# Padded x filled by DMAs, and GpSimd in VectorE's place for the y sum and half of each segment product, in a fused state-space, attention and expert kernel

**Trace summary.** How to read it: one execution, slowest core, us unless ns; L and a number is a source line. 1 busy time by engine, 2 the same in 40 slices (tenths; PEclk the granted TensorE clock), 3 DMA queues, 4 the chain that set the end, 5 groups by cost and what they waited for, 6 DMA issues and landing times.

```text
span 282.6 us, 6763 instructions; the slowest of 8 cores (278.9 to 282.6 us)
## 1 busy us (share of the span) xinstructions
PE 230.0 (81%) x2576; PEld 149.6 (53%) x2576; DVE 217.3 (77%) x557; ACT 171.2 (61%) x310; POOL 70.6 (25%) x120
## 2 busy tenths in 40 slices
PE   1739787879795986886763899999999889999993
PEld 1525574467555643553330444444444438889993
DVE  1299787999997899689899787988889523568554
ACT  3435724828872776297810579898888694636210
POOL 9000536650962488920000120101010100000000
PEclk9995869987997799899675699999999999999999
DMA  4842701001000363403423760000000000000000
GB/s 108 235 122 57 126 2 17 2 0 14 3 3 0 69 145 86 114 3 84 115 70 95 211 279 3 2 0 2 2 0 2 2 1 3 0 2 0 19 2 19
DMA packets 26644, 14.29 MB, mean 51 GB/s; under 512 B 13332, under 2 KB 25236, under 8 KB 26228
## 3 DMA queue, kind: packets, MB, share of 16 engines
q1 hardware_dynamic: 26612, 13.86, 19.2%
HBM read 11.04 MB, written 3.60 MB: 52 GB/s over the span
## 4 chain that ended last, share of the span: by engine, by line
PE 42%; issue 17%; POOL 17%; DVE 10%; ACT 6%; DMA 4%; SPq 3%; POOLq 0%; DVEq 0%; ACTq 0%
PE bank L1532 10%; PE bank L1545 9%; POOL x_pad L661 8%; PE bank L1515 5%; POOL x_to L671 5%; PE bank L1561 5%; DVE row_max L1729 4%; PE bank L1465 4%; DMA w_modT<-in_wmod 2%; DVE row_max L1733 2%; POOL x_ds L666 2%; POOL x_dt L654 2%; ACT over L1601 1%; PE bank L1473 1%; DVE over L1721 1%
## 5 line engine op out<-in xcount | busy, mean ns | idle before, releaser
L1647 ACT ACTIVATE seg_mix<-bank 128x1024 f32<-128x1024 f32 x64 | 62.3, 1025 | 21.3 <-PE bank L1515 20.9
L1733 DVE TENSOR_REDUCE row_max<-bank 128x1 f32<-128x512 f32 (+1 forms) x72 | 45.9, 683 | 5.5 <-PE bank L1465 5.3
L1532 PE MATMUL bank<-seg_mix,v 128*32 128x256 f32 x512 | 34.2, 385 | 0.0
L1465 PE MATMUL bank<-k,q 64*128 64x256 bf16 (+1 forms) x128 | 26.0, 370 | 5.0 <-DVE row_max L1729 3.8
L1515 PE MATMUL bank<-q,k 64*128 64x256 bf16 x256 | 27.9, 277 | 0.9 <-ACT seg_mix L1647 0.9
L661 POOL TENSOR_TENSOR x_pad<-rows,dt 32x256 f32<-32x256 f32 x32 | 25.0, 782 | 2.0
L1674 POOL CAST max_rows<-neg_max 128x8 bf16<-128x8 f32 x8 | 1.7, 218 | 91.2 <-DVE neg_max L1741 91.2
L1632 ACT ACTIVATE seg_rhs<-bank 128x512 f32<-128x512 f32 x16 | 9.6, 597 | 23.5 <-PE bank L1545 23.4
L1791 DVE TENSOR_TENSOR seg_rhs<-seg_rhs,bank 128x512 f32<-128x512 f32 x16 | 11.0, 687 | 15.1 <-ACT seg_rhs L1632 13.8
L805 DVE SCALAR_TENSOR_TENSOR conv<-pre,conv_w,conv 128x256 f32<-128x256 f32 x48 | 21.0, 494 | 0.0
L1532 PEld LDWEIGHTS bank<-seg_mix,v 128*32 128x32 f32 x512 | 13.4, 109 | 12.9 <-issue 5.4
(11 more groups left out here) (212 smaller groups left out, 507.0 us busy)
## 6 DMA issues: line engine op xcount, KB each, us to landing
k<-k_stack SPq DMA_DIRECT2D x3, 512.0 KB, 4.7
q<-q_stack SPq DMA_DIRECT2D x4, 256.0 KB, 4.6
x_pad<-in_w_T SPq DMA_DIRECT2D x1, 1024.0 KB, 8.2
xc<-in_w_T SPq DMA_DIRECT2D x1, 1024.0 KB, 11.4
x_to<-in_w_T SPq DMA_DIRECT2D x1, 1024.0 KB, 13.4
seg_rhs<-in_neg_delta SPq DMA_DIRECT2D x4, 192.0 KB
k_stack<-qk_part SPq DMA_DIRECT2D x4, 192.0 KB, 2.2
x_all<-in_u_own SPq DMA_DIRECT2D x1, 512.0 KB, 5.9
```

What stands on the lines that cost most here:

```text
L1465: last = MM(bank[:, bank_of[entry] + beside, i * (end - begin):(i + 1) * (end - begin)], q[half_rows(odd), pair, queries(of, slice(t * P, ...
L1532: last = MM(bank[32 * h:32 * h + 32, 6, 0:COLS], v_pad[:, kt, u % QUADS * HEADS + h, :], probs[:, n % RING, slot_of(h), :], start=(kt == 0 ...
L1647: A(probs[:, n % RING, :, :].rearrange("p h s -> p (h s)"), bank[:, 2 * (n % 2):2 * (n % 2) + 2, :].rearrange("p k s -> p (k s)"), ACT.Exp ...
L1733: V.tensor_reduce(row_max[:, of, r, t * HEADS + heads.start:t * HEADS + heads.stop:heads.step], frm.rearrange("p (h s) -> p h s", h=len(he ...
```

**Starting point.**

- time, median of 3 runs: 284.98 us (284.97 to 285.70)
- the profiled execution: 284.4 us, span 282.6 us on the slowest core
- PE busy: 230.0 us (81%)
- DVE busy: 217.3 us (77%)
- ACT busy: 171.2 us (61%)
- POOL busy: 70.6 us (25%)
- chain that ended last, by engine: PE 42%, issue 17%, POOL 17%, DVE 10%, ACT 6%, DMA 4%

**Reference program.**

```python
x = L0_attn_u                                    # (4, 1024, 128)
h = _layernorm(x) * (1 + ca) + sa
x = x + ga * state_space(h)
h = _layernorm(x) * (1 + cb) + sb
x = x + gb * attention_and_experts(h)

# state_space: 32 heads of 8 channels, a state of 128, chunks
dt = softplus(zxbcdt[..., -NHEADS:] + dt_bias);  A = -exp(A_log)
x, Bm, Cm = split(silu(conv4(xBC)))
X, A = x * dt[..., None], A * dt
A_cs = cumsum(A);  L = exp(_segsum(A))           # per head, lower triangle
Y_diag = einsum('bclhn,bcshn,bhcls,bcshp->bclhp', C, B, L, X)
states = einsum('bclhn,bhcl,bclhp->bchpn', B, decay_states, X)
Y_off  = einsum('bclhn,bchpn,bhcl->bclhp', C, states, exp(A_cs))
y = layernorm(Y_diag + Y_off) * ln_w * silu(z) @ out_proj_w.T
# attention_and_experts: 16 heads of 8, softmax; then 8 experts of 256, the top 2 of them weighted
```

**Change tried.**

`x_pad` is laid out as four copies of a row of 256 channels, each with only its own block's 32 partitions filled. Four DMAs for each tile copy `x_dt` into it, issued by SyncE, in place of GpSimd's four products. GpSimd makes the second half of each tile's `mix` and the sum `y_off + y_in`, both VectorE's before. The diagonal matmul reads its `x_pad` columns in four strided pieces. All tables of places are new, for every engine, and also `LATER_AT`, `O_AT` and `HALF_AT` of the attention strips; most places of the state-space part lie 1 to 8 lower.

```diff
+    xpad_landed = [sem(f"xpad_landed{k}") for k in range(2)]
+    mix_ready = [sem(f"mix_ready{f}") for f in range(2)]
...
+        def pad_inputs(i):                       # on SyncE
+            if i == 0:
+                sp.wait_ge(pads_zeroed, 1)
+            sp.wait_ge(xdt_ready, i + 1)
+            wait(sp, ydiag_ready, 2 * (i - 1))
+            for k in range(NB):
+                own = slice(k * BL, (k + 1) * BL)
+                sp.dma_start(x_pad[own, i % 2, k, :], x_dt[own, i % 2, :]).then_inc(xpad_landed[i % 2], 16)
...
         def inputs_of_tile(i):                   # on GpSimd
...
+            wait(pool, xpad_landed[s], 16 * NB * (i // 2))
             POOL.tensor_tensor(as_heads(x_dt[:, s, :]), x_rows, spread(dt[:, of, heads], HP),
                                ALU.mult).then_inc(xdt_ready, 1)
             pool.wait_ge(xdt_ready, i + 1)
-            wait(pool, ydiag_ready, 2 * (i - 1))
-            for k in range(NB):
-                own = slice(k * BL, (k + 1) * BL)
-                last = POOL.tensor_tensor(x_pad[own, s, :, k * HP:(k + 1) * HP],
-                                          x_rows[own], spread(dt[own, of, heads], HP), ALU.mult)
-            last.then_inc(xpad_ready, 1)
-            pool.wait_ge(xpad_ready, i + 1)
...
+        def join_y(i):                           # on GpSimd
+            pool.wait_ge(yoff_decayed, i + 1)
+            POOL.tensor_tensor(y_off[:], y_off[:], y_in[:], ALU.add).then_inc(yoff_joined, 1)
+
+        def mix_heads(f):                        # on GpSimd, f = 1 only
+            def half(i):
+                n = 2 * i + f
+                pool.wait_ge(rows_ready, i + 1)
+                pool.wait_ge(seg_ready, n + 1)
+                wait(pool, ydiag_ready, n + 1 - RING)
+                POOL.tensor_tensor(mix[:, n % RING, :].rearrange("p (h l) -> p h l", h=HALF),
+                                seg[:, n % RING, :].rearrange("p (h l) -> p h l", h=HALF),
+                                repeat(cb_block[:, i % 2, :], HALF), ALU.mult).then_inc(mix_ready[f], 1)
+            return half
...
-        run([((22.0, 40.8, 49.1, 62.0, 71.7, 83.0, 90.7, 98.5), inputs_of_tile),
-             ((40.2, 48.4, 61.4, 71.1, 82.3, 90.1, 97.8, 105.6), scale_state)])
+        run([((24.7, 37.6, 47.9, 57.2, 61.2, 68.4, 84.1, 89.3), inputs_of_tile),
+             ((36.4, 46.6, 54.1, 66.6, 75.6, 83.5, 93.3, 99.9), scale_state),
+             ((35.1, 45.3, 56.0, 65.3, 76.3, 82.2, 88.1, 97.7), mix_heads(1)),
+             ((37.0, 47.2, 60.5, 67.7, 79.9, 87.5, 94.0, 99.3), join_y)])
...
         def decay_y_off(i):                      # on VectorE
...
-            dve.wait_ge(yoff_decayed, i + 1)
-            V.tensor_tensor(y_off[:], y_off[:], y_in[:], ALU.add).then_inc(yoff_joined, 1)
...
-             ((32.4, 48.2, 52.9, 65.2, 83.6, 92.0, 95.3, 100.2), mix_heads(1)),
...
         def diagonal(f):                         # on TensorE
...
-                                  mix[:, n % RING, at:at + BL], x_pad[:, i % 2, head, :], start=True, stop=True)
+                                  mix[:, n % RING, at:at + BL], x_pad[:, i % 2, :, head * HP:(head + 1) * HP], start=True, stop=True)
...
-            "x_pad": sb("x_pad", [P, 2, NH, NB * HP]),
+            "x_pad": sb("x_pad", [P, 2, NB, DI]),
```

SyncE's pieces, before and after:

```diff
-        run([((21.3, 41.4, 56.0, 80.7), build_segments),
-             ((23.3, -34.9, -1.9, 29.4), late_loads),
-             ((82.7, 93.5, 113.1, 128.6), store_qk),
-             ((83.1, 98.3, 119.3, 134.0), load_qk)])
+        run([((18.7, 40.6, 55.8, 77.3), build_segments),
+             ((31.4, 38.4, 43.5, 58.7, 60.9, 75.1, 81.3, 91.3), pad_inputs),
+             ((21.6, -34.9, -1.9, 29.4), late_loads),
+             ((70.7, 87.9, 107.9, 123.8), store_qk),
+             ((80.2, 93.5, 114.4, 129.0), load_qk)])
```

More of the change, by code:

```diff
@@ L36 @@
 UNITS = HALVES * QUADS
[L38 to L44, removed]
+FILL_AT = (101.1, 102.4, 102.8, 104.2, 105.2, 107.3, 107.7, 109.9, 110.4, 111.9, 114.4, 115.8, 116.7, 117.7,
+           118.6, 119.5, 120.6, 121.0, 123.2, 123.4, 123.8, 124.8, 126.5, 128.2)
+READ_AT = (103.8, 104.8, 105.7, 106.5, 109.0, 109.9, 110.8, 113.9, 115.4, 116.2, 117.2, 118.1, 119.1, 119.9,
+           120.8, 121.7, 122.1, 123.3, 125.0, 126.6, 127.7, 128.8, 130.0, 131.1)
+RAISE_AT = (102.7, 103.2, 104.2, 105.4, 106.1, 107.8, 109.5, 110.9, 111.4, 114.3, 116.1, 116.6, 118.0, 118.5,
+            119.5, 120.4)
+NEGATE_AT = (100.3,)
 AFTER_MAX = 3
@@ L120, in state_space_and_qkv @@
     USES_AT = (
[L121 to L132, removed]
+        {"xn": (7.8, 23.8, 37.1, 58.9),
+         "bc": (11.5, 29.5, 39.8, 62.6),
+         "cs": (15.3, 32.7, 47.4, 73.4),
+         "g": (55.1, 76.8, 91.6, 109.2),
+         "out": (56.6, 78.3, 93.3, 110.8),
+         "n2": (67.2, 84.8, 100.8, 120.1),
+         "qv": (68.8, 86.0, 105.7, 121.7)},
+        {"dt": (8.7, 27.6, 40.8, 62.1),
+         "x": (13.5, 30.5, 47.9, 63.6),
+         "sums": (21.1, 35.3, 50.7, 71.7),
+         "z": (24.7, 38.0, 55.7, 75.8),
+         "k": (69.6, 86.8, 106.7, 122.7)})
     number = [{(use, u): n for n, (_, use, u) in enumerate(sorted((at, use, u) for use, places in uses.items()
@@ L277, in state_space_and_qkv @@
     xds_ready = sem("xds_ready")
-    xpad_ready = sem("xpad_ready")
+    xpad_landed = [sem(f"xpad_landed{k}") for k in range(2)]
     xto_ready = sem("xto_ready")
@@ L281, in state_space_and_qkv @@
     seg_ready = sem("seg_ready")
-    mix_ready = sem("mix_ready")
+    mix_ready = [sem(f"mix_ready{f}") for f in range(2)]
     ydiag_ready = sem("ydiag_ready")
@@ L517, in copy_rows @@
             act.wait_ge(turned_ready, i + 1)
-            wait(act, xpad_ready, i - 1)
-            wait(act, mix_ready, 2 * (i - 1))
+            wait(act, xdt_ready, i - 1)
+            for f in range(2):
+                wait(act, mix_ready[f], i - 1)
             wait(act, product_ready, i - 1)
@@ L528, in half @@
                 act.wait_ge(diff_ready, n + 1)
-                wait(act, mix_ready, n + 1 - RING)
+                wait(act, mix_ready[f], i + 1 - RING // 2)
                 A(seg[:, n % RING, :], bank[:, 4 + f, :], ACT.Exp).then_inc(seg_ready, 1)
@@ L613, in second_part @@
             nc.scalar.copy(qk_part[:, 1, :], qk_rest[:]).then_inc(part1_ready, 1)
[L615 to L637, removed]
@@ new lines, in scalar @@
+        run([((8.8, 26.3, 39.1, 59.5), modulate),
+             ((16.8, -7.6, 25.4, 56.7), other_rstd),
+             ((12.9, -19.3, 13.7, 45.0), negate_A),
+             ((13.6, 31.0, 45.1, 64.0), copy_channels(0, 'bc', slice(2, 4))),
+             ((12.2, 29.0, 42.7, 63.9), softplus_exp),
+             ((15.4, 32.4, 49.1, 66.2), copy_channels(1, 'x', slice(0, 2))),
+             ((12.8, 29.7, 43.3, 67.9), softplus_ln),
+             ((24.0, 37.3, 54.8, 72.4), decay),
+             ((26.9, 40.0, 56.8, 78.7), silus),
+             ((52.7, 74.6, 90.3, 104.9), rstd_of_y),
+             ((53.8, 75.1, 90.9, 108.4), scale_y),
+             ((55.9, 77.6, 92.6, 110.1), copy_gT),
+             ((60.1, 81.0, 96.4, 113.4), rstd_of_x1),
+             ((62.3, 82.7, 97.7, 115.0), rms_of_h2),
+             ((65.5, 83.8, 98.8, 117.2), scale_h2),
+             ((68.1, 85.3, 103.7, 121.0), copy_n2T),
+             ((70.1, 87.0, 107.2, 123.2), first_part),
+             ((69.8, 87.8, 106.9, 122.9), copy_v),
+             ((72.0, 88.6, 110.6, 125.1), second_part),
+             ((29.9, 33.9, 43.9, 51.1, 61.1, 70.6, 82.0, 89.0), copy_rows),
+             ((30.5, 43.4, 50.5, 60.6, 63.3, 80.1, 84.6, 89.8), exponential(0)),
+             ((34.4, 44.6, 55.2, 61.7, 74.1, 81.5, 86.4, 96.9), exponential(1)),
+             ((39.6, 46.6, 59.2, 67.6, 78.1, 85.8, 93.1, 99.7), copy_y)],
@@ L763, in dt_last @@
             dve.wait_ge(ln_ready, u + 1)
-            wait(dve, xpad_ready, G * (u - DECAYS + 1))
+            wait(dve, xdt_ready, G * (u - DECAYS + 1))
             in_dt.settle(dve)
@@ L852, in half @@
                                 seg[:, n % RING, :].rearrange("p (h l) -> p h l", h=HALF),
-                                repeat(cb_block[:, i % 2, :], HALF), ALU.mult).then_inc(mix_ready, 1)
+                                repeat(cb_block[:, i % 2, :], HALF), ALU.mult).then_inc(mix_ready[f], 1)
             return half
@@ L937, in second_rest @@
             V.tensor_tensor(qk_part[:, 2, :], qk_rest[:], qk_part[:, 1, :], ALU.subtract).then_inc(split_ready, 1)
[L939 to L962, removed]
-             ((32.4, 48.2, 52.9, 65.2, 83.6, 92.0, 95.3, 100.2), mix_heads(1)),
-             ((43.0, 48.8, 62.9, 72.5, 87.3, 90.3, 98.9, 105.2), decay_y_off),
-             ((41.4, 53.8, 62.5, 72.1, 83.2, 91.6, 103.2, 107.8), add_state),
-             ((44.8, 52.1, 66.8, 76.7, 89.5, 96.0, 101.0, 107.0), add_y)],
@@ new lines, in vector @@
+        run([((6.5, 21.0, 28.9, 41.6), normalise_x),
+             ((14.4, -15.1, 17.9, 49.2), other_means),
+             ((13.6, -41.3, -8.3, 23.0), widen_c),
```

(49 more changed lines are left out.)

**Forecast.** VectorE and GpSimd were taken to share the bound in the eight state-space tiles, VectorE to bound what follows. The end was to move by 3 + 2 - 1 = 4 us, to 281.0 us, between 278.2 and 285.2.

**Effect.** New time over old: 0.990, so faster.

The kernel after takes 282.4 us (median; the kernel before 285.3 beside it); the ratio to before is 0.990, 95% interval 0.986 to 0.993, so it is faster by 1.0%, or 3.0 us. In one of the kernel's four executions the cores of one die ran at a lower granted clock and it took 297.6 us; that one is left out of the ratio.

The account below looks back on a forecast made before the run.

Parts of the forecast that it names:

- GpSimd's relief: Last two state-space tiles: 3.1 us of products leave GpSimd per tile, less the unhidden part of 2.0 us coming; some 3 us.
- VectorE's relief: State-space tiles where VectorE sets the pace: it loses 11.0 us of work, partly taken up by TensorE waits; counted 2 us.
- lost in the new order: The new order of the engines' pieces was predicted to lose 1 us.
- most of the chain: State-space tiles: most of the chain of waits was said to run through GpSimd's inputs of a tile, padded copy first.
- 19.47 of 20 us: Middle of the state-space tiles: VectorE's busy time, read as VectorE sharing the bound there with GpSimd at the end.
- How long the half product takes: On GpSimd: a 512-column product at most twice the 654 ns of 256 columns, 1.3 us; the sum 0.65 us.
- cost about nothing: Padded-x DMAs in the state-space tiles: they have the time of the decayed forms to land in, so almost no cost.
- its strongest way to be wrong: DMAs stuck in SyncE's order and slow half products before the diagonal matmuls: 1 us per tile, 288 us; slower: 0.13.
- is kept: After the state-space tiles: VectorE bounds what follows, 8.00 of 8 us in the row maxima, so an earlier start is kept.

**Why the prediction was right in its time, and wrong in three of its terms.**

The change replaces GpSimd's padded-x products by DMAs, moves eight half products and eight sums from VectorE to GpSimd, and puts every engine's pieces in a new order. It makes the kernel 3.0 us faster (ratio 0.990, 0.986 to 0.993). The prediction was 4 us, as 3 from GpSimd's relief, 2 from VectorE's relief, and 1 lost in the new order. Measured one behind the other they are 4.5 us lost by the new order alone, 9.5 gained by the DMAs in it, and 2.0 lost by the move of VectorE's pieces. The time lies in the predicted range because terms that were off by 6.5, 4.0 and 3.5 us cancel, which is luck. All differences here are those of the ratios to the kernel before, measured beside each kernel, times 285 us.

**The main cause.** The gain comes from padded x by DMA, in the new order. With the DMAs and the new order, and VectorE's pieces left on VectorE, the kernel took 280.2 us (0.983 of before). With the new order alone it took 290.0 us, with the DMAs alone in the old order 293.1 or 288.5 us by their place in SyncE's queue, and with the DMAs undone in the changed kernel 294.6 us. So neither part as it was run gives anything alone, and together they give 5.0 us (1.75%). Which of the many new places the DMAs need is open: in both runs in the old order TensorE still waited for them.

**GpSimd's relief: the mechanism was right, its size was not.** The prediction had the padded products ahead of what the state needs, and counted only the last two tiles, 3 us. In the new order the DMAs are worth 9.5 us with VectorE's pieces on VectorE, and 12.3 with them on GpSimd. The page before had the size: its chain of waits by line gives the padded products 8% of the span, 22.6 us, and they are the products of the first seven of the eight tiles.

```profile
PE bank L1532 10%; PE bank L1545 9%; POOL x_pad L661 8%; PE bank L1515 5%; POOL x_to L671 5%; PE bank L1561 5%; DVE row_max L1729 4%; PE bank L1465 4%; DMA w_modT<-in_wmod 2%; DVE row_max L1733 2%; POOL x_ds L666 2%; POOL x_dt L654 2%; ACT over L1601 1%; PE bank L1473 1%; DVE over L1721 1%
```

That "most of the chain" runs there through GpSimd's inputs is too much, though: GpSimd's 17% are 48 of some 119 us, the largest part but not most. From the new order with GpSimd's products to the same with the DMAs, GpSimd's share of the chain goes from 20% to 1%. What the prediction left out is the other half: VectorE's busy time falls by 8.3 us on the same 557 instructions, because GpSimd's instructions hold VectorE's. So the 19.47 of 20 us that were read as VectorE's load hold time in which it was held. How much of the 9.5 us is the one and how much the other is not separated by these runs; both move together when the products go.

**VectorE's relief: wrong in its sign.** 11.0 us of work leave VectorE, and the prediction counted 2 us for it. With the two pieces back on VectorE the kernel was 2.0 us faster (280.2 us), and VectorE, which needs 10.4 us for them there, was busy only 2.5 us more (210.1 for 207.6, mean of the eight cores). Two things are in this.

The first is why nothing was gained: the state-space part ends alike, at 112.7 us with the pieces on GpSimd and at 112.8 with them on VectorE (median core), because the work that left came back as longer instructions. In the slowest core of the changed kernel an instruction of VectorE on 64 columns, 0.22 us at its other places, lasted 2.95 us, while GpSimd made part of a tile's inputs and then the half product behind them. VectorE and the ScalarE instruction that waited for it, then GpSimd:

```profile
71.69 2.95 DVE L766 SCALAR_TENSOR_TENSOR dt_abs<-dt_v 128x64 f32<-128x64 f32 x1
74.67 0.26 ACT L488 ACTIVATE dt_u<-dt_abs 128x64 f32<-128x64 f32 x1 [2.37 <-DVE dt_abs L766]
```

```profile
71.54 1.79 POOL L677 TENSOR_TENSOR x_to<-x_dt,decays 32x256 f32<-32x256 f32 x3
73.30 1.25 POOL L691 TENSOR_TENSOR seg_mix<-seg_mix,cb_block 128x512 f32<-128x512 f32 x1
```

Its end, 74.64, is GpSimd's end, 74.55. Most meetings are shorter. On the same core a convolution tap, 0.47 us at most of its places, took 0.85 and ended while GpSimd's instructions went on:

```profile
54.76 0.85 DVE L828 SCALAR_TENSOR_TENSOR conv<-pre,conv_w,conv 128x256 f32<-128x256 f32 x1
```

```profile
54.63 0.69 POOL L672 TENSOR_TENSOR x_ds<-x_dt,decays 128x256 f32<-128x256 f32 x1
55.29 2.16 POOL L677 TENSOR_TENSOR x_to<-x_dt,decays 32x256 f32<-32x256 f32 x3
```

The direct measure is eight spare products on GpSimd that nothing waits for, added to the kernel of 280.2 us: 8.5 us of GpSimd's time, 9.5 us more of VectorE's, a state-space part that ends 9.9 us later, and 288.6 us, 7.1 us slower.

The second is where the 2.0 us were lost: not in the state-space part, but behind it, up to h2, the attention's input. In the new order the cores with TensorE's granted clock at 1.00 over the 12 us behind the state take 13.2 to 14.0 us to h2, with the pieces on either engine, and those with 0.72 or less take 14.9 to 17.9. In the changed kernel the slowest core is of the second kind (0.67, and 17.4 us to h2); with the pieces on VectorE no core is. With the half products alone on GpSimd the kernel took 284.1 us; all eight cores had 0.57 to 0.86 there and took 15.4 to 17.9 us to h2, while the state-space part ended at 113.3 us. So the half products alone cost 3.2 us, with the sums moved too it was 2.0, and the difference is hardly clear of the intervals (0.991 to 0.997, and 0.986 to 0.993). That the loss goes with the clock is read from these traces, one execution of each kernel; no run changed the clock alone, and what places its fall there is open.

The Trainium skill, page "SBUF — State Buffer", section "SBUF: two separate sides", says that VectorE and GpSimd share a pair of SBUF ports, which one of them holds for a whole instruction while the other waits, when VectorE's instruction has two SBUF inputs or runs in a two-port mode. By that rule, the traces agree on which instructions are held: `dt_abs` has two SBUF inputs (`dt_v` twice) and was held 2.95 us, and VectorE's products that read a PSUM bank kept their time (`y_off<-bank,decays` 412 ns before, 392 to 417 ns after). They go further in one point: VectorE was at times held not for one instruction of GpSimd but for the run of them, four in the rows with 2.95 us, and five with both moves in the old order, where a half product that takes VectorE 0.68 us elsewhere took 4.00. And in the convolution tap's rows it did not wait for the run.

**How long the half product takes: right.** At most 1.3 us was estimated from a product of 256 columns, and 1.30 us was measured; VectorE needs 0.79 us for it before, and 0.68 when nothing holds it. The sum was put at 0.65 us and took 0.81. The Trainium skill, page "GPSIMD Engine Reference", section "4.1 Engine selection", puts a product of two inputs at about twice the time on GpSimd, and says to use VectorE for it; these rows have 1.4 times for the sum (0.81 for 0.59 us) and 1.6 to 1.9 for the half product.

**The DMAs "cost about nothing": true only where the new order puts them.** Each lands 1.9 us after its issue, and four of them take SyncE 2.4 us to issue. In the kernel after TensorE's diagonal matmuls never wait for them: on all eight cores they had landed 2.4 us or more before. In the old order, placed right behind the inputs, they stood behind the stores and loads of q and k: TensorE waited 7.63 us at one tile and 8.8 to 15.6 us in all, and the kernel took 293.1 us. Three of them placed earlier gave back 5.1 us, and left TensorE 3.7 to 7.9 us of such waits. The prediction named this queue as its strongest way to be wrong, and gave it 288 us (its own 8 us more than 281 make 289); the new order avoids it.

**"1 us lost in the new order": wrong, it cuts both ways.** Without the DMAs the new order costs 4.5 us (290.0 us), with them it is worth 7.1 us (288.5 to 280.2 us), a part of which is the DMAs' own places in SyncE's queue. An order is laid for the durations and the places of work that it was made with, so its price alone says nothing of its price in the change.

**An earlier end "is kept": for the most part.** On the median core the state-space part ends 8.6 us sooner, and the execution 5.3 us sooner: 2.3 us are given back before h2, 0.2 before the first exponential and 0.8 in the attention. The 2.3 us go with the new order: with the granted clock at 1.00 over the 12 us behind the state, the cores of all kernels in it take 13.2 to 14.0 us from the state to h2, those of the kernels with all of the old order, at 0.95 or more, 10.7 to 11.3. The rest, from 5.3 us on the median core to 3.0 us in the time, is the slowest core's: in the profiled execution its state-space part ended 2.8 us behind the median core's, and then TensorE was granted 0.50 of its clock from 120 to 128 us, where core 5 had 1.00 and its own half-speed stretch from 128 us on, and h2 came 17.4 us after the state instead of 13.4. What places that stretch on one core is not settled. With VectorE's pieces left on VectorE the cores lay closer: over all executions behind the ratios the slowest core has 278.0 us for 280.1, the median core 276.6 for 276.3. That, not the median core, is the 2.0 us between the two kernels.

**What to carry to other kernels.**

Before work goes from VectorE to GpSimd, count GpSimd's time as taken from VectorE, and not only VectorE's time as saved: 11.0 us moved made VectorE 2.5 us less busy and the state-space part no shorter, and 8.5 us of added GpSimd work cost 7.1 us. Work that a DMA can do, a copy into a padded layout here, is better taken off GpSimd altogether, for it relieves both engines, if its issues are placed ahead of whatever waits long in the same queue. Judge a move together with the order of pieces that is laid for it: here neither, as it was run, gave anything alone. And look at the chain of waits for the share of the piece that goes, over all stages: it had 22.6 us where the prediction counted 3.

**What the runs showed of the hardware.**

- An instruction of VectorE that reads only SBUF and meets GpSimd's lasts longer. Mostly it is some 0.4 us (a convolution tap 0.85 us for 0.47), and GpSimd goes on; at some places it is held until a run of back-to-back GpSimd instructions ends: 2.95 us for 0.22, 2.51 for 0.19, 4.00 for 0.68 us. What decides between the two is open. Both instructions with two SBUF inputs and one with a single SBUF input (`dt_w<-dt_u`) were held so long; VectorE's instructions with a PSUM input were not (392 to 417 ns, eight of them), and the reciprocal with a single SBUF input (`dt_r<-dt_w`) kept its 553 ns.
- The profile counts the held time as VectorE's busy time. A busy time that grows on the same instructions (210.2 to 219.7 us) is the sign of it.
- A 32 KB DMA from SBUF to SBUF takes 1.9 us from issue to landing in the kernel after (2.2 and 2.4 us in those of the old order), and 0.6 us of its queue to issue.
- One stage, with the same instructions, took 13.3 us on one core of an execution, with TensorE's granted clock at 1.00, and 17.4 us on another, with 0.67; the metric takes the slower.
